# A two-layer decoder kernel: weights prepared in the steps of the first loop, a folded cross attention, and a longer planned hold of one bank in the second loop

## What was changed

Loop 1 has no common preparation any more. Its loads are split into groups with a semaphore each, and are issued between the loads of the items; Wq and Wk come as whole rows and VectorE puts them into their padded tiles. Each constant is made in a step of item 0, and waited for where it is first used. The values step of the cross attention is gone: Wv and Wo are multiplied once (`fold_cross`), the bias is folded in, and the mean of the context is written as 128 columns of `cT`. The step `vg` stands at offset 1 instead of -1, `encode` at 7 instead of 6. The matmul of the small counts takes bf16. GpSimd clears v, enc and trans. In loop 2, the planned hold of the bank of `y2` is 1.4 steps instead of 0.8.

```diff
-        at_least_small = sb("at_least_small", [P, 4, 4])
+        at_least_small = sb("at_least_small", [P, 4, 4], BF16)
         ones_bf = sb("ones_bf", [P, P], BF16)
-        ones_sq = sb("ones_sq", [P, P])
...
-        cT = two("cT", [P, S_CTX + 1])
+        cT = sets(6, "cT", [P, S_CTX + P])
         csum = two("csum", [P, 1])
-        vx = sets(4, "vx", [P, N])
...
+        qk_loads = [(wq_raw[:], A["L0_attn_Wq"]), (wk_raw[:], A["L0_attn_Wk"])]
+        splat_loads = [
+            (sp_raw[:], A["L0_attn_splat_positions"]),
+            (scl[:, 0:1], col(A["L0_attn_splat_scales"])), (imp[:, 0:1], col(A["L0_attn_splat_importance"])),
+        ]
+        vg_loads = [(wv[:], A["L0_attn_Wv"]), (wg[:], A["L0_attn_Wg"]), (bg[:, 0:1], col(A["L0_attn_bg"]))]
...
         stages = [
-            (8, "max_rows"), (24, "mixed"), (27, "project_out"), (31, "cross_out"), (22, "normalise"),
+            (8, "max_rows"), (24, "mixed"), (27, "project_out"), (16, "fold_cross"), (31, "cross_out"), (22, "normalise"),
             (5, "decide0"), (9, "decide1"), (1, "candidates0"), (5, "candidates1"),
             (-11, "load"), (33, "store"), (-8, "q0"), (-6, "k0"), (-4, "q1"), (-2, "k1"), (5, "gather"),
             (-5, "distances"), (-4, "read_distances"), (-3, "influence0"), (2, "influence"),
-            (-10, "project_x"), (-1, "vg"), (1, "cross_values"), (3, "influence_tm"), (6, "encode"),
+            (-10, "project_x"), (1, "vg"), (3, "influence_tm"), (7, "encode"),
             (4, "count0"), (8, "count1"), (10, "transform"), (11, "read_transform"), (12, "decode"), (14, "flow"),
             (15, "read_flow"), (21, "heads_T"), (23, "mix"),
+            (-7, "splats"), (-2, "gate_bias"), (0, "magnitudes"), (11, "turn_out"),
             (-8, "split_q0"), (-6, "split_k0"), (-4, "split_q1"), (-2, "split_k1"), (8, "turn_rows"),
         ]
 
...
-            pe.wait_ge(loaded, 16 * len(loads))
-            pe.wait_ge(pool_ready, 1)
-            w_ps = banks[0]
-            pe.transpose(w_ps[:, 0:P], wv_raw[:], ident[:])
-            pe.transpose(w_ps[:, P:2 * P], wo_raw[:], ident[:])
-            pe.transpose(w_ps[:, 256:256 + NS], sp_raw[:], ident[0:NS, 0:NS])
-            pe.transpose(w_ps[0:64, 320:320 + NS], bt_raw[:], ident[0:NS, 0:NS]).then_inc(wT_ps, 1)
-            pe.wait_ge(setup_done, 3)
...
+                if u == 0 and half == 0:
+                    pe.wait_ge(wq_ready if name == "q" else wk_ready, 1)
...
-            def cross_values(u):
-                pe.wait_ge(*cT_ready.at(u + 1))
-                ps = ring.open(pe, "vx", u, held=0.7)
-                pe.matmul(ps[:, 0:S_CTX + 1], wv_x[:], cT[u][:], start=True, stop=True).then_inc(ring.filled("vx", u), 1)
+            def fold_cross(u):
+                if u:
+                    return
+                pe.wait_ge(bias3_ready, 1)
+                ring.wait_read(pe, "woT")
+                ps = ring.open(pe, "w_x", held=0.9)
+                pe.matmul(ps[:, 0:D], wv_raw[:], wo_x[:], start=True, stop=True)
+                pe.matmul(ps[0:3, D:2 * D], bv_x[:], wo_x[:], start=True, stop=True).then_inc(ring.filled("w_x"), 1)
 
...
-                pe.matmul(ps[:, 256:272], ones_sq[:], at_least_small[:].rearrange("p a n -> p (a n)"),
+                pe.matmul(ps[:, 256:272], ones_bf[:], at_least_small[:].rearrange("p a n -> p (a n)"),
...
-                ring.wait_read(pe, "vx", u)
+                if u == 0:
+                    pe.wait_ge(w_x_ready, 1)
+                    pe.wait_ge(parts_ready, 1)
+                pe.wait_ge(*cT_ready.at(u + 1))
                 ps = ring.open(pe, "yx", u, held=0.8)
                 for t in range(NT):
-                    pe.matmul(ps[:, t * D:(t + 1) * D], vx[u][:, t * P:(t + 1) * P], wo_x[:], start=True, stop=False)
+                    pe.matmul(ps[:, t * D:(t + 1) * D], cT[u][:, t * S_CTX:t * S_CTX + P], w_x[:], start=True, stop=False)
                     mm = pe.matmul(ps[:, t * D:(t + 1) * D], ones_bf[0:3, :], bo_x3[:], start=False, stop=True)
...
-            act.wait_ge(cleared, 1)
-            for dst, src in loads[1::2]:
-                act.dma_start(dst, src, allow_slow_non_contiguous=True).then_inc(loaded, 16)
-            act.wait_ge(wT_ps, 1)
-            act.activation(wv_x[:], banks[0][:, 0:P], ACT.Copy)
-            act.activation(wo_x[:], banks[0][:, P:2 * P], ACT.Copy)
-            act.activation(sp[:], banks[0][:, 256:256 + NS], ACT.Copy, scale=-2.0)
-            act.activation(ident_r[:], ident[:], ACT.Copy)
-            act.activation(bt[:], banks[0][0:64, 320:320 + NS], ACT.Copy).then_inc(setup_done, 1)
-            act.wait_ge(setup_done, 3)
+            act.dma_start(*qk_loads[1]).then_inc(qk_loaded, 16)
+            for dst, src in splat_loads:
+                act.dma_start(dst, src, allow_slow_non_contiguous=True).then_inc(splat_loaded, 16)
...
-                act.activation(cT[u][:, S_CTX:S_CTX + 1], csum[u][:], ACT.Copy, scale=1.0 / S_CTX)\
+                act.activation(cT[u][:, S_CTX:], csum[u][:].to_broadcast([P, P]), ACT.Copy, scale=1.0 / S_CTX)\
                     .then_inc(cT_ready.sem, 1)
 
-            def cross_values(u):
-                ps = ring.wait(act, "vx", u)
-                act.activation(vx[u][:, 0:S_CTX], ps[:, 0:S_CTX], ACT.Identity, bias=bv_x[:])
-                act.activation(vx[u][:, S_CTX:N], ps[:, S_CTX:S_CTX + 1].to_broadcast([P, N - S_CTX]), ACT.Identity,
-                               bias=bv_x[:]).then_inc(ring.read("vx", u), 1)
+            def fold_cross(u):
+                if u:
+                    return
+                ps = ring.wait(act, "w_x")
+                act.activation(w_x[:], ps[:, 0:D], ACT.Copy).then_inc(w_x_ready, 1)
...
-            dve.memset(wq[:], 0.0)
-            dve.memset(wk[:], 0.0).then_inc(cleared, 1)
+            setup = Chain(dve, dve_setup)
+            setup.add(dve.memset(wk[:], 0.0))
+            setup.add(dve.memset(wq[:], 0.0))
+            dve.memset(ones64[:], 1.0).then_inc(ones_ready, 1)
             dve.memset(ones_row[:], 1.0)
-            dve.memset(ones64[:], 1.0)
             dve.memset(ones_bf[:], 1.0)
-            dve.memset(ones_sq[:], 1.0)
             dve.memset(K["eps_half"][:], -0.5)
-            for s in range(3):
-                dve.memset(v[s][:], 0.0)
-            for s in range(2):
-                dve.memset(enc[s][:], 0.0)
-                dve.memset(trans[s][:], 1.0)
             for i, k in enumerate(ranks):
                 dve.memset(need[:, i:i + 1], float(k))
             dve.memset(K["thr"][:], 0)
             dve.memset(bit[:], 1 << 30)
-            setup = Chain(dve, dve_setup)
             setup(dve.memset(mags_small[:], -1.0))
-            for s in range(3):
-                dve.memset(v[s][:, :, :, DH0:DH0 + 1], 1.0)
-
+            dve.wait_ge(qk_loaded, 16 * len(qk_loads))
+            for i in range(3):
+                ins = dve.tensor_scalar(wq[:, :, :, DH0 * i:DH0 * (i + 1)], wq_raw[:].rearrange(heads, g=GROUPS, j=4),
+                                        DH0 ** -0.5, None, ALU.mult)
+            ins.then_inc(wq_ready, 1)
+            for i in range(3):
+                ins = dve.tensor_copy(wk[:, :, :, DH0 * i:DH0 * (i + 1)], wk_raw[:].rearrange(heads, g=GROUPS, j=4))
+            ins.then_inc(wk_ready, 1)
             dve.wait_ge(pool_ready, 1)
             setup(dve.tensor_copy(split[:, 0:1], split_i[:, 0:1]))
             for k in range(3):
...
-            dve.wait_ge(loaded, 16 * len(loads))
-            setup(dve.tensor_scalar(wq[:], wq[:], DH0 ** -0.5, None, ALU.mult))
-            three_parts(dve, setup, bo_x3, bo_x, bo_work, pick)
-            setup(dve.tensor_scalar(wo[:], wo[:], 0.5 * SPLAT, None, ALU.mult))
-
...
+            dve.sem_inc(split_ready, 1)
+
+            def splats(u):
+                if u:
+                    return
+                dve.wait_ge(splat_loaded, 16 * len(splat_loads))
+                link(dve.tensor_tensor(sp_sq[:], sp_raw[:], sp_raw[:], ALU.mult))
+                link(dve.tensor_reduce(s2[:], sp_sq[:], AX.X, ALU.add))
+                link(dve.tensor_scalar(scl[:, 1:2].bitcast(I32), scl[:, 0:1].bitcast(I32), 0x7FFFFFFF, None, ALU.bitwise_and))
+                link(dve.tensor_scalar(imp[:, 1:2].bitcast(I32), imp[:, 0:1].bitcast(I32), 0x7FFFFFFF, None, ALU.bitwise_and))
+                link(dve.tensor_scalar(scl[:, 1:2], scl[:, 1:2], 1e-6, None, ALU.max))
+                link(dve.tensor_tensor(scl[:, 1:2], scl[:, 1:2], scl[:, 1:2], ALU.mult))
+                link(dve.reciprocal(scl[:, 2:3], scl[:, 1:2]))
+                dve.tensor_scalar(scl[:, 3:4], scl[:, 2:3], -0.5, None, ALU.mult).then_inc(splat_ready, 1)
+
...
+            def magnitudes(u):
+                if u:
+                    return
+                dve.wait_ge(ffn_loaded, 16 * len(ffn_loads))
+                for dst, w in ((mags[:, 0:512], K["w1"][:]), (mags[:, 512:1024], K["w2"][:].rearrange("p c n -> p (c n)")),
```

(174 more changed lines are left out.)

21 lines of the change are left out of this document (7 added, 14 removed).

## The program it belongs to

```python
def _L0_attn_ref(x, Wq, Wk, Wv, Wo, splat_positions, splat_scales, splat_importance, We, be, Wt, bt, Wd, bd, Wg, bg):
    ...                                            # 16 heads of 8
    scores = jnp.einsum('bqhd,bkhd->bhqk', q, k) * Dh ** (-0.5)
    attn = jax.nn.softmax(scores, axis=-1)
    std_out = jnp.einsum('bhqk,bkhd->bqhd', attn, v).reshape(B, N, D)
    x2 = jnp.sum(x * x, axis=-1, keepdims=True)
    s2 = jnp.sum(splat_positions * splat_positions, axis=-1)
    d2 = jnp.maximum(x2 + s2[None, None, :] - 2.0 * jnp.einsum('bnd,sd->bns', x, splat_positions), 0.0)
    scales = jnp.maximum(jnp.abs(splat_scales), 1e-06)
    infl = jnp.exp(-0.5 * d2 / (scales * scales)) * jnp.abs(splat_importance)
    total = jnp.maximum(jnp.sum(infl, axis=1), 1e-08)
    gathered = jnp.einsum('bns,bnd->bsd', infl, x) / total[..., None]
    enc = jax.nn.relu(gathered @ We + be)
    trans = jnp.einsum('bsd,sde->bse', enc, Wt) + bt
    dec = trans @ Wd + bd
    flow = jnp.einsum('bns,bsd->bnd', infl, dec)
    flow = flow * jax.nn.sigmoid(x @ Wg + bg)
    out = (STD_RATIO * std_out + SPLAT_RATIO * flow) @ Wo

def _L0_xattn_ref(x, c, Wq, bq, Wk, bk, Wv, bv, Wo, bo):
    ...                                            # local mask: the first 64 queries see one key each,
    v = (c @ Wv.T + bv)...                         # the others none, which gives the mean of all values
    ...
    return out @ Wo.T + bo

def _perturb_attractive(w, scale=SCALE, sparsity=SPARSITY):
    a = jnp.abs(w)
    ...
    thr_bot = s[k - 1]                             # s: the sorted magnitudes
    thr_top = s[n - k]
    tier = jnp.where(a >= thr_top, -1.0, jnp.where(a <= thr_bot, 1.0, 0.0))
    return w + scale * w * tier
...
x = _layernorm(x + _L0_attn_ref(x, ...))
x = _layernorm(x + _L0_xattn_ref(x, ctx_1024, ...))
x = _layernorm(x + _L0_ffn_ref(x, ...))
x = _layernorm(x + _L1_attn_ref(x, ...))
x = _layernorm(x + _L1_xattn_ref(x, ctx_1024, ...))
x = _layernorm(x + _L1_ffn_ref(x, ...))
```

## The kernel as it stood

| | before |
|---|---|
| median of three runs | 2068.36 us |
| the profiled execution's own time | 2066.4 us |
| its span in the profile | 2064.7 us |
| TensorE matmuls busy | 1747.8 us (85%) |
| VectorE busy | 1386.7 us (67%) |
| ScalarE busy | 1208.4 us (59%) |
| GpSimd busy | 1034.1 us (50%) |

### One profiled run, no edit

How to read it: one execution, slowest core, us unless ns; L and a number is a source line. 1 busy time by engine, 2 the same in 40 slices (tenths; PEclk the granted TensorE clock), 3 DMA queues, 4 the chain that set the end, 5 groups by cost and what they waited for, 6 DMA issues and landing times. The chain is left out here.

```text
span 2064.7 us, 43022 instructions
## 1 busy us (share of the span) xinstructions
PE 1747.8 (85%) x15192; PEld 1323.1 (64%) x15192; DVE 1386.7 (67%) x4612; ACT 1208.4 (59%) x2909; POOL 1034.1 (50%) x1578
## 2 busy tenths in 40 slices
PE   3899989998589999999999999998839999569940
PEld 1666666665477777777777777766625666459940
DVE  3777776775567787788877787887647886441127
ACT  1465555554378877777777777775414776234412
POOL 0546565655335665566655565566421233145365
PEclk9789898998799999999999999999957999669975
DMA  4000000000300000000000000000000000055422
GB/s 57 9 6 14 15 14 9 14 11 8 91 1 1 2 1 6 8 6 8 6 8 4 4 8 7 5 4 5 6 25 10 24 27 23 26 110 78 65 61 82
DMA packets 70108, 44.76 MB, mean 22 GB/s; under 512 B 26432, under 2 KB 62410, under 8 KB 69706
## 3 DMA queue, kind: packets, MB, share of 16 engines
q1 hardware_dynamic: 55256, 29.79, 5.3%
q0 software_dynamic: 4608, 9.45, 3.3%
q10 hardware_dynamic: 10034, 2.77, 0.7%
HBM read 27.31 MB, written 14.16 MB: 20 GB/s over the span
## 5 line engine op out<-in xcount | busy, mean ns | idle before, releaser
L2141 POOL TENSOR_SCALAR probs<-probs,rsums 128x128 f32<-128x128 f32 (+1 forms) x512 | 208.7, 426 | 340.8 <-DVE rsums L2038 340.0
L946 POOL TENSOR_SCALAR at_least<-magnitudes,candidates 128x512 bf16<-128x512 f32 x128 | 198.0, 1562 | 208.8 <-DVE candidates L842 208.8
L2022 DVE CUSTOM_DVE_ANT_0 probs<-dist,pq,nmin 128x128 f32<-128x128 f32 (+1 forms) x512 | 181.3, 409 | 109.1 <-PE pq L1497 108.7
L1762 ACT ACTIVATE probs<-probs,low 128x130 f32<-128x130 f32 (+1 forms) x512 | 227.7, 461 | 6.3 <-DVE low L2022 6.2
L913 DVE TENSOR_REDUCE negmax<-ps_scores 128x4 f32<-128x1024 f32 x128 | 156.5, 1223 | 102.3 <-PE ps_scores L573 100.6
L731 ACT ACTIVATE pT<-ps_scoresT 128x1024 f32<-128x1024 f32 x128 | 131.0, 1024 | 78.2 <-PE ps_scoresT L582 70.9
L2032 DVE COPY pT<-pq 128x384 f32<-128x384 f32 x256 | 130.0, 549 | 4.2 <-PE pq L1512 4.2
L1675 ACT ACTIVATE qn<-pq 128x512 f32<-128x512 f32 x128 | 77.2, 603 | 81.4 <-PE pq L1354 79.8
L1497 PE MATMUL pq<-k1T,q1T 64*128 64x128 f32 (+1 forms) x1024 | 119.3, 351 | 0.6 <-ACT k1T L1690 0.5
L3123 POOL DMA_INDIRECT m_x<-token_rows,m_idx_put x80 | 75.8, 947 | 80.0 <-DVE m_idx_put L3053 32.8
L3075 DVE COPY m_y<-pm 128x256 f32<-128x256 f32 x40 | 17.0, 424 | 140.4 <-PE pm L2961 140.4
(11 more groups left out here) (531 smaller groups left out, 5363.0 us busy)
## 6 DMA issues: line engine op xcount, KB each, us to landing
expert_answers<-m_y SPq DMA_DIRECT2D x40, 128.0 KB, 2.0
m_w<-in_L_ffn_moe_w_dram SPq DMA_DIRECT2D x16, 256.0 KB, 5.8
x<-in_x_dram SPq DMA_DIRECT2D x16, 128.0 KB, 2.1
x_mid<-x SPq DMA_DIRECT2D x16, 128.0 KB, 1.9
y<-x_mid SPq DMA_DIRECT2D x16, 128.0 KB, 2.8
x_mid<-y SPq DMA_DIRECT2D x16, 128.0 KB, 1.8
cx<-x_mid SPq DMA_DIRECT2D x8, 256.0 KB, 3.0
token_rows<-c_hn SPq DMA_DIRECT2D x8, 256.0 KB, 2.0
```

Of the source, the lines that this page charges most:

```text
L946: pool.tensor_scalar(at_least[:, a, :], mags[:, 512 * (a // 2):512 * (a // 2) + 512], cf[:, a:a + 1], None, ALU.is_ge).then_inc(mask_ready ...
L1762: ins = act.activation(probs[:, a, keys_nulls(i, w)], probs[:, a, keys_nulls(i, w)], ACT.Exp, bias=low[:, a, i:i + 1], scale=-1.0, accum_o ...
L2022: ins = dve.tensor_tensor_reduce(probs[:, a + t, keys(i, w)], dist[:, (1 - t) * P:N], ps[:, t * P:t * P + w], slopes[h], nmin[u][:, t, h:h ...
L2141: ins = pool.tensor_scalar(probs[:, a + t, keys(i, w)], probs[:, a + t, keys(i, w)], rsums[:, a + t, i:i + 1], 1.0, ALU.mult, ALU.mult)
```

## Measured

Change in run time: -3.5%.

| | before | after |
|---|---|---|
| median | 2068.75 us (10 runs, 2064.49 to 2079.4) | 1997.42 us (9 runs, 1989.0 to 2005.18) |
| ratio | | 0.9652, 95% interval 0.9627 to 0.9676 |
| span of the profiled execution | 2064.7 us | 1998.2 us |
| TensorE matmuls busy | 1747.8 us (85%) | 1740.1 us (87%) |
| VectorE busy | 1386.7 us (67%) | 1381.9 us (69%) |

What follows compares the result with a forecast made beforehand. The prediction took TensorE to bound the first loop and to be nearly always busy in the second. From 2068.4 us it took 21 us (start) and 9 us (loop 1 steps), 0 for the hold: 2038 us, between 2022 and 2050.

Steps and rivals of the forecast that it cites:

- The hold: Loop 2: holding y2's bank longer removes no work, a changed bank order may move little; 0, within 5 us.
- The start: Start of loop 1: first step at about 7 us, 23 us less, minus 2 us of late constants; net 21 us.
- the constants that came back on VectorE: Start of loop 1: splat constants and magnitudes return later on VectorE, partly in gaps; 2 us charged.
- The steps of loop 1: Steady part of loop 1, bound by TensorE: less TensorE work, partly lost to other waits; 9 us gain.
- The removed work: Loop 1, TensorE: 6.8 us of values matmul gone, 12.3 us of small counts perhaps halved; some 13 us less.
- The strongest counter-case: Both loops: 2 us more wait per loop 2 item, fill stalled 10 us; 42 us back, 2080 us; slower: chance 0.02.
- Its other half: Start of loop 1: late constants and the later gate step stall the loop's fill by another 10 us.

## Review

### Why the forecast fell short of the gain

The kernel gained 71 us (2068.75 to 1997.42 us), where 30 us were forecast. The largest part of the gain, and the main cause of what the forecast missed, is the planned hold in loop 2 of the bank of y2, the output of the cross attention. With only this hold changed in the kernel before, the time fell by 34.6 us (2030.88 against 2065.48 us). With only the hold put back in the changed kernel, it rose by 27.2 us (2024.6 against 1997.42 us; 30 us by the ratios to the kernel before, 0.9798 and 0.9652). In loop 2 itself it is worth 35 to 40 us whichever traces are paired: 978.3 and 979.9 us with a hold of 0.8, and 940.1, 941.7, 941.5 and 943.6 us with 1.4. The rest of the 71 us, about 37 to 44 us, is the start and the steps of loop 1, for which 30 us were forecast.

- **The hold (forecast: 0, within 5 us).** This is the step that failed. It was argued that a longer hold removes no work, and that TensorE is busy 191 of 200 us. Both are true. But in that stretch (900 to 1100 us) 5.9 of the 8.9 idle us were one wait. In all of loop 2, TensorE stood still for VectorE's read of y2's bank for 19.7 us in the step `null` (L1345), 4.5 us in `v2` (L1445) and 1.1 us in `v` (L1354), and the waits in the trace of the kernel before named them. The hold is only a number in the plan, so what had to be asked is which step is given the bank next and whether its reader is through. With 0.8 it was `null`, 1.08 steps later in 10 of 15 cases. VectorE reads the bank 6.3 us after its last matmul ends (831.77 to 838.05 us in one item), because other work stands ahead in VectorE's order. With 1.4 it is mostly `v`, three openings later, and nobody waits for it. That it is the bank and not the step `null` was shown by keeping only `null` off it: `v2` took the bank and waited 18.2 us, and the ratio to the kernel before was 0.999 (0.9962 to 1.0017).
- **Its size.** The idle time of TensorE in loop 2 fell by 25 us, and its busy time by another 13 us for the same 6383 matmul records, at a granted clock of 0.98 instead of 0.96 (2.4 GHz being 1.00). With the hold alone changed it was the same (886.6 us, 0.97), and with the hold alone put back the busy time was 899.3 us again, at 0.96. So the waits cost 25 us of standing still and another 13 us through the clock. The Trainium skill ("TensorE: Matmul & The Clock Gate", section "What's actually happening") says that a gate sets the engine's clock by how busy it has been recently; in loop 2 the trace agrees, as the clock rose where only waits went.
- **The start (forecast: 21 us net).** The size is of the right order, but its reason was incomplete. The first step had been estimated at 7 us and came at 4.34 us, 25.9 us earlier than before (30.25 us). The first scores came 30.4 us earlier (45.9 to 15.5 us), some 2 us of it because the step `vg` now stands behind them; of the 2 us charged for the constants that came back on VectorE, nothing shows up to there. But the end of loop 1 gave 9 to 12 us back: it took 51.8 to 51.9 us at a clock of 0.77 in all four profiles in which loop 1 starts late (first scores at 45 to 46 us), and 60.9 to 63.8 us at 0.53 to 0.58 in all three in which it starts early. Holding back the start of the changed kernel by 29 us was enough to bring the 51.9 us back. In the total, the early start was worth 20.0 us with the old steps and the longer hold (2030.88 us started late, 2010.89 us started early) and 29.3 us in the changed kernel (2026.69 us with its start held back, against 1997.42 us); four runs of a kernel scatter over 8 to 18 us, so the two are not told apart. That they enclose the 21 us is in part luck, as the forecast did not name the clock.
- **The steps of loop 1 (forecast: 9 us).** The removed work was sized rightly: 6.8 us of values, and 12.3 us of small counts that became 5.7 us, together 13.4 us. The matmuls of `fold_cross` took 0.9 us; 3 us had been charged for this step. Putting the old work back into the changed kernel cost 13.5 us (2010.89 us). Where both start late, the kernel before with the longer hold and the changed kernel with its start held back, the new steps gained only 4.2 us (2030.88 to 2026.69 us), with ratios of 0.983 (0.9784 to 0.9876) and 0.9808 (0.977 to 0.9845). The forecast's 9 us lies between the two, and the runs do not tell these apart either. The granted clock moves a stretch by as much: the same new program took 427.9 us from first to last scores at 0.89, and 443.9 and 448.2 us at 0.84, and the old steps took 446.8 to 451.1 us at 0.88. Why the clock differs between profiles of the same steps stays open.
- **The strongest counter-case.** It was said that a new order of banks might make each item of loop 2 wait 2 us more. The size of such a wait was right (1.97 us in the item at 838.60 us), but it was already there before the change, and went. Its other half, late constants that stall the fill of the first loop by 10 us, did not come: the first scores were 30.4 us earlier.
- **The range** (2022 to 2050 us) gave the bank order 5 us, though the waits for this one bank were 25 us and the clock added 13 us. The last part of the kernel, whose code did not change, adds to the gain in the two profiles: it took 534.9 us instead of 541.8 us, at a clock of 0.84 against 0.82. In the profiles of the five other kernels it took 536 to 542 us, and this was not traced further.

### What to carry to other kernels

In a ring of PSUM banks, a planned hold has to last until the reader has read, and the reader's own order counts, not the end of the matmuls. Ask of every wait of TensorE which bank it is for and who had it last; here a longer hold took the wait out without moving any work (34.6 us), while keeping the single step off the bank passed the wait to the next one (18.2 us). A change that "removes no work" is worth what waits stand in the trace around it, and what the clock adds to them (here 25 us of waits and 13 us of busy time).

### What the runs showed of the hardware

The end of loop 1 shows the same work at two clocks. After the change, 475 to 510 us (columns: stretch, length, busy us of PE, PEld, DVE, ACT and POOL, granted clock, DMA share, GB/s):

```profile
475.00:490.00 15.00, 14.90 (x82) 9.20 (x81) 2.59 (x11) 5.86 (x8) 2.52 (x4) 0.50 0.00 1
490.00:510.00 20.00, 17.00 (x95) 9.91 (x95) 6.89 (x24) 4.61 (x7) 7.13 (x12) 0.50 0.02 7
```

and before, the steps that answer to them, 500 to 532 us:

```profile
500.00:515.00 15.00, 13.76 (x143) 10.17 (x136) 2.59 (x12) 6.17 (x10) 2.52 (x4) 0.77 0.04 12
515.00:532.00 17.00, 12.93 (x110) 7.95 (x108) 7.27 (x26) 6.58 (x9) 7.07 (x12) 0.97 0.03 9
```

One and the same group of 16 matmuls, after and then before:

```profile
477.49 1.94 PE L640 MATMUL ps<-pT,v 128*32 128x256 f32 x16
...
513.82 1.07 PE L595 MATMUL ps<-pT,v 128*32 128x256 f32 x16
```

After the change TensorE has matmuls in flight for 14.90 of 15 us and is still granted 0.50 (1.2 GHz), and stays there to the end of the loop; before, it stands idle more and is granted 0.77 and then 0.97. In both traces the matmuls are slow right behind the 64 short matmuls (4 columns) of the step `transform`, which begin at 469.58 us after and at 501.76 us before. Before, a group of four transposed scores is back from 0.79 us to 0.50 us at 510.71 us; after, it takes 0.79 us up to the last one, at 498.12 us. The Trainium skill's page "TensorE: Matmul & The Clock Gate" ("What's actually happening") has the busy engine at 2.4 GHz; by the busy time of the profile this stretch disagrees, and the measurement decides. What is shown is that moving the whole loop changed the clock of its last steps: with nothing but its start held back by 29 us, the changed kernel took 51.9 us at 0.77 for the end of loop 1 instead of 63.8 us at 0.53; what sets it there stays open.
